# Projected pairwise products on 8 cores: one head load, pair 0 stored by feature, AW in three loads, A doubled for 13 pairs

**Profiler page.** The page is one execution under the profiler, slowest core; times in us unless marked ns, Lnnn a source line. Parts: engine busy times, 40 slices in busy tenths (PEclk is TensorE's granted clock), DMA queues, the critical chain, the costliest instruction groups (busy, mean ns, idle before and its releaser), DMA issues.

```text
span 59.0 us, 323 instructions; the slowest of 8 cores (57.4 to 59.0 us)
## 1 busy us (share of the span) xinstructions
PE 4.3 (7%) x128; PEld 3.7 (6%) x128; DVE 35.5 (60%) x17; POOL 0.2 (0%) x4
## 2 busy tenths in 40 slices
PE   0030062960000000000000000000000000000000
PEld 0020042950000000000000000000000000000000
DVE  0038409999999999999999999999400000000000
POOL 1000000000000000000000000000000000000000
DMA  0699799499999999999999999999999999999800
GB/s 0 196 247 129 210 383 417 196 378 400 406 350 333 361 372 345 345 350 350 345 328 356 356 356 361 350 339 345 339 356 367 350 361 345 339 356 350 345 39 11
DMA packets 3025, 18.37 MB, mean 311 GB/s; under 512 B 336, under 2 KB 592, under 8 KB 1104
## 3 DMA queue, kind: packets, MB, share of 16 engines
q10 hardware_dynamic: 2448, 16.78, 80.0%
q1 hardware_dynamic: 576, 1.57, 10.3%
HBM read 1.57 MB, written 16.78 MB: 311 GB/s over the span
## 4 chain that ended last, share of the span: by engine, by line
DVE 52%; DMA 10%; DVEq 4%; PE 2%; SPq 1%; issue 0%
DVE products_sb L112 52%; DMA aw_sb<-aw_near 10%; DVEq L42 4%; PE ps_proj L99 2%; SPq L70 1%; SPq L69 1%
## 5 line engine op out<-in xcount | busy, mean ns | idle before, releaser
L112 DVE TENSOR_TENSOR products_sb<-ps_proj,head_sb 128x2048 f32<-128x2048 f32 (+2 forms) x17 | 35.5, 2156 | 6.4 <-PE ps_proj L99 6.2
L99 PE MATMUL ps_proj<-aw_sb 64*64 64x64 f32 x120 | 3.8, 315 | 5.1 <-DMA aw_sb<-aw_near 4.0
L99 PEld LDWEIGHTS ps_proj<-aw_sb 64*64 64x64 f32 x120 | 3.4, 220 | 5.5 <-DMA aw_sb<-aw_near 4.2
L99 PE MATMUL ps_proj<-head_sb 64*64 64x64 f32 x8 | 0.5, 339 | 3.4 <-DMA head_sb<-head 3.4
L99 PEld LDWEIGHTS ps_proj<-head_sb 64*64 64x64 f32 x8 | 0.3, 203 | 3.4 <-DMA head_sb<-head 3.4
L140 POOL MEMSET const-bfloat16-1.0<- 128x1 bf16 x1 | 0.1, 101 | 0.0
L140 POOL MEMSET const-uint8-127<- 128x1 uint8 x1 | 0.1, 101 | 0.0
L140 POOL MEMSET const-float32-0.0<- 128x1 f32 x1 | 0.1, 98 | 0.2 <-issue 0.2
L140 POOL MEMSET const-float32-1.0<- 128x1 f32 x1 | 0.1, 98 | 0.0
## 6 DMA issues: line engine op xcount, KB each, us to landing
products<-products_sb ACTq DMA_DIRECT2D x15, 1024.0 KB, 12.5
aw_sb<-aw_far SPq DMA_DIRECT2D x1, 768.0 KB, 7.8
products<-products_sb ACTq DMA_DIRECT2D x1, 768.0 KB, 5.8
head_sb<-b_rest SPq DMA_DIRECT2D x1, 384.0 KB, 3.6
products<-products_sb ACTq DMA_DIRECT2D x1, 256.0 KB, 6.0
head_sb<-head SPq DMA_DIRECT2D x1, 192.0 KB, 2.6
aw_sb<-aw_near SPq DMA_DIRECT2D x1, 192.0 KB, 6.2
```

Source lines behind the costliest of these rows:

```text
L99: last = nc.tensor.matmul(ps_proj[half * ROWS:(half + 1) * ROWS, q, h, k * E:(k + 1) * E], a, w, start=True, stop=True)
L112: nc.vector.tensor_tensor(products[:, a:z].rearrange("p (h g e) -> p h g e", h=2, e=E), proj.to_broadcast(shape), b.to_broadcast(shape), A ...
```

**Timings so far.**

| what | before |
|---|---|
| time, median of 2 runs | 60.9 us (60.88 to 60.92) |
| profiled execution, its own time | 60.82 us |
| its span, slowest core | 59.0 us (cores 57.4 to 59.0) |
| VectorE busy | 35.5 us (60%), 17 instructions |
| TensorE busy | 4.3 us (7%), 128 matmuls |
| GpSimd busy | 0.2 us |
| DMA over the span | 18.37 MB, 311 GB/s |
| queue of the stores | 2448 packets, 16.78 MB, 80.0% of 16 engines |
| queue of the loads | 576 packets, 1.57 MB, 10.3% of 16 engines |

**Task.**

```python
proj = jnp.einsum('bfe,fde->bfd', inputs_A, W)          # A, B: 512 x 32 x 64, W: 32 x 64 x 64, f32
p = proj[:, :, None, :] * inputs_B[:, None, :, :]       # 512 x 32 x 32 x 64
return p.reshape(B_, F_ * F_, E_)
```

**Patch.** Four things are changed. The head load holds A and W of pair 0 and all of B (576 KB). Pair 0 is cut by its feature h instead of along B, so that each piece has one feature and 1024 elements per partition. AW is loaded in three parts: near (pairs 1 and 2, 128 KB) at once, mid (pairs 3 to 7, 320 KB) once the first product is ready, far (pairs 8 to 15, 512 KB) once the second is. For mid and far, GpSimd copies A twice side by side, so that one matmul with 128 columns of A fills both partition halves of PSUM: two matmuls a pair in place of four.

```diff
-PIECES = [(0, 0, HEAD_G), (0, HEAD_G, G)] + [(j, 0, G) for j in range(1, PAIRS)]
-GROUPS = (range(0, 1), range(1, 4), range(4, 8), range(8, 16))
+PIECES = ([(0, 0, 1, 0, G), (0, 1, 2, 0, G)]
+          + [(j, 0, 2, 0, G) for j in range(1, PAIRS)])
+HEAD, NEAR, MID, FAR = range(0, 1), range(1, 3), range(3, 8), range(8, 16)
+GROUPS = (HEAD, NEAR, MID, FAR)
+MID_AFTER, FAR_AFTER = 1, 2
...
         @block.sync
         def _(sp):
-            in_head = AW + HEAD_G * E
-            sp.dma_start(head_sb[:, 0:in_head], head[:, :]).then_inc(head_loaded, 16)
-            sp.dma_start(head_sb[:, in_head:], b_rest[:, :]).then_inc(b_rest_loaded, 16)
-            sp.dma_start(aw_sb[:, 0:NEAR, :], aw_near[:, :, :]).then_inc(aw_near_loaded, 16)
-            sp.dma_start(aw_sb[:, NEAR:, :], aw_far[:, :, :]).then_inc(aw_far_loaded, 16)
+            sp.dma_start(head_sb[:, :], head[:, :]).then_inc(head_loaded, 16)
+            sp.dma_start(near_sb[:, :, :], near[:, :, :]).then_inc(near_loaded, 16)
+            sp.wait_ge(products_ready, MID_AFTER)
+            sp.dma_start(mid_sb[:, :, :], mid[:, :, :]).then_inc(mid_loaded, 16)
+            sp.wait_ge(products_ready, FAR_AFTER)
+            sp.dma_start(far_sb[:, :, :], far[:, :, :]).then_inc(far_loaded, 16)
             sp.wait_ge(stored, 16 * len(PIECES))
...
+        @block.gpsimd
+        def _(pool):
+            def double(twice, once, pairs):
+                a = once[:, :, 0:ROWS].rearrange("p j (o r) -> p j o r", o=1)
+                nc.gpsimd.tensor_copy(
+                    twice[:, :, :, :],
+                    a.to_broadcast([P, len(pairs), 2, ROWS])).then_inc(a_doubled, 1)
+
+            pool.wait_ge(mid_loaded, 16)
+            double(mid_twice, mid_sb, MID)
+            pool.wait_ge(far_loaded, 16)
+            double(far_twice, far_sb, FAR)
...
+            def both_halves(q, k, twice, aw):
+                for h in range(2):
+                    rows = slice(h * E, (h + 1) * E)
+                    last = nc.tensor.matmul(
+                        ps_proj[:, q, h, k * E:(k + 1) * E],
+                        twice[rows, k, :, :].rearrange("p o r -> p (o r)"), aw[rows, ROWS:AW],
+                        start=True, stop=True)
+                return last
...
+            pe.wait_ge(head_loaded, 16)
+            quadrants(0, 0, head_sb[:, 0:AW]).then_inc(proj_ready, 1)
+            pe.wait_ge(near_loaded, 16)
+            for k in range(len(NEAR)):
+                last = quadrants(1, k, near_sb[:, k, :])
+            last.then_inc(proj_ready, 1)
+            pe.wait_ge(a_doubled, 1)
+            for k in range(len(MID)):
+                last = both_halves(2, k, mid_twice, mid_sb[:, k, :])
+            last.then_inc(proj_ready, 1)
+            pe.wait_ge(a_doubled, 2)
+            for k in range(len(FAR)):
+                last = both_halves(3, k, far_twice, far_sb[:, k, :])
+            last.then_inc(proj_ready, 1)
```

More of the change, by code:

```diff
@@ L11, with projected_pairwise_products @@
 E = 64
-PSUM_BANK = 512
 G = 16
-HEAD_G = 4
 PAIRS = 16
 ROWS = 64
-PIECES = [(0, 0, HEAD_G), (0, HEAD_G, G)] + [(j, 0, G) for j in range(1, PAIRS)]
-GROUPS = (range(0, 1), range(1, 4), range(4, 8), range(8, 16))
+AW = ROWS + E
+PSUM_BANK = 512
+PIECES = ([(0, 0, 1, 0, G), (0, 1, 2, 0, G)]
[3 more added lines that the diff above has]
+MID_AFTER, FAR_AFTER = 1, 2
 def piece_spans():
     spans, at = [], 0
-    for _, g0, g1 in PIECES:
-        spans.append((at, at + 2 * (g1 - g0) * E))
+    for _, h0, h1, g0, g1 in PIECES:
+        spans.append((at, at + (h1 - h0) * (g1 - g0) * E))
         at = spans[-1][1]
     return spans
-def projected_pairwise_products(nc, head, b_rest, aw_near, aw_far, out):
+def projected_pairwise_products(nc, head, near, mid, far, out):
     SPANS = piece_spans()
-    NEAR = aw_near.shape[1]
-    AW = ROWS + E
     with ExitStack() as ctx:
@@ L82, in _, with quadrants @@
         @block.tensor
         def _(pe):
[L84 to L102, removed]
+            def quadrants(q, k, aw):
+                for h in range(2):
+                    rows = slice(h * E, (h + 1) * E)
+                    for half in range(2):
+                        last = nc.tensor.matmul(
+                            ps_proj[half * ROWS:(half + 1) * ROWS, q, h, k * E:(k + 1) * E],
+                            aw[rows, 0:ROWS], aw[rows, ROWS:AW], start=True, stop=True)
+                return last
@@ L104, in _, with multiply @@
+            last.then_inc(proj_ready, 1)
         @block.vector
         def _(dve):
-            def multiply(n, q, k):
-                _, g0, g1 = PIECES[n]
+            def multiply(n):
+                j, h0, h1, g0, g1 = PIECES[n]
+                q = [j in pairs for pairs in GROUPS].index(True)
+                k = j - GROUPS[q].start
                 a, z = SPANS[n]
-                shape = [P, 2, g1 - g0, E]
-                proj = ps_proj[:, q, :, k * E:(k + 1) * E].rearrange("p h (o e) -> p h o e", o=1)
+                shape = [P, h1 - h0, g1 - g0, E]
+                proj = ps_proj[:, q, h0:h1, k * E:(k + 1) * E].rearrange("p h (o e) -> p h o e", o=1)
@@ L111, in multiply @@
                 b = head_sb[:, AW + g0 * E:AW + g1 * E].rearrange("p (o g e) -> p o g e", o=1, e=E)
                 nc.vector.tensor_tensor(
-                    products[:, a:z].rearrange("p (h g e) -> p h g e", h=2, e=E),
+                    products[:, a:z].rearrange("p (h g e) -> p h g e", h=h1 - h0, e=E),
                     proj.to_broadcast(shape), b.to_broadcast(shape),
                     ALU.mult).then_inc(products_ready, 1)
[L117 to L127, removed]
+            dve.wait_ge(proj_ready, 1)
@@ L130 @@
+            for n, (j, h0, h1, g0, g1) in enumerate(PIECES):
+                if n == 0:
+                    dve.wait_ge(head_loaded, 16)
+                if j == NEAR.start:
+                    dve.wait_ge(proj_ready, 2)
+                elif j == MID.start:
+                    dve.wait_ge(proj_ready, 3)
+                elif j == FAR.start:
+                    dve.wait_ge(proj_ready, 4)
+                multiply(n)
 def kernel(r_inputs_A, r_inputs_B, L0_rec_W):
@@ L152 @@
         A_cols = A_core.reshape(ROWS, PAIRS, 2, E).transpose(2, 3, 1, 0).reshape(P, PAIRS, ROWS)
-        AW = np.concatenate([A_cols, W_cols], axis=2)
+        aw = np.concatenate([A_cols, W_cols], axis=2)
         B_rows = B_core.reshape(ROWS, 2, G * E).transpose(1, 0, 2).reshape(P, G * E)
         arrays.append({
-            "head": np.ascontiguousarray(np.concatenate([AW[:, 0], B_rows[:, :HEAD_G * E]], axis=1)),
-            "b_rest": np.ascontiguousarray(B_rows[:, HEAD_G * E:]),
-            "aw_near": np.ascontiguousarray(AW[:, 1:1 + near]),
-            "aw_far": np.ascontiguousarray(AW[:, 1 + near:])})
+            "head": np.ascontiguousarray(np.concatenate([aw[:, 0], B_rows], axis=1)),
+            "near": np.ascontiguousarray(aw[:, NEAR.start:NEAR.stop]),
+            "mid": np.ascontiguousarray(aw[:, MID.start:MID.stop]),
+            "far": np.ascontiguousarray(aw[:, FAR.start:FAR.stop])})
     results = run_bass_kernel_spmd(nc, arrays, core_ids=list(range(CORES))).results
@@ L165 @@
         flat = np.asarray(r["products"]).reshape(-1)
-        for (j, g0, g1), (a, z) in zip(PIECES, spans):
-            y[c, :, j, :, :, g0:g1] = (flat[a * P:z * P].reshape(2, ROWS, 2, g1 - g0, E)
-                                       .transpose(1, 2, 0, 3, 4))
+        for (j, h0, h1, g0, g1), (a, z) in zip(PIECES, spans):
+            y[c, :, j, h0:h1, :, g0:g1] = (flat[a * P:z * P].reshape(2, ROWS, h1 - h0, g1 - g0, E)
+                                           .transpose(1, 2, 0, 3, 4))
     return y.reshape(batch, F * F, E)
```

26 lines of the change are left out of this document (16 added, 10 removed).

**After the run.** Slower: a run takes 1.8% more time than it did.

The changed kernel takes 62.05 us (median of 11 runs, 61.71 to 62.54) against 60.92 us before (10 runs): a ratio of 1.018, 95% interval 1.015 to 1.021, or 1.1 us slower. The profiled execution took 62.23 us with spans of 59.0 to 60.5 us, core 0 the slowest; its instructions fell from 323 to 221.

What follows compares the result with a forecast made beforehand. The prediction took the stores to bound the kernel: with 2.62 MB moved by 12 us as before, nothing won or lost, the span stays near 59.0 us and the time near 60.8 us, range 60.0 to 61.6 us.

Steps and rivals of the forecast that it cites:

- The stores bound the kernel, and the bytes moved before their stream is full set the end.: Whole kernel: stores run at 354 GB/s from 15 to 55 us; bytes moved before their stream is continuous set the end.
- 2.62 MB moved by 12 us, nothing won or lost.: First 12 us: the changed kernel moves 2.62 MB, as core 3 did before, so the time neither falls nor rises.
- The sum: First 12 us: 0.72 MB loaded plus 4.6 us at 414 GB/s of mixed loads and stores, giving 2.62 MB.
- The first product at 6.95 us, its store flowing from about 7.4.: Pair 0: head landed at 5.2 us, 0.55 us of TensorE, 1.2 us multiply; product at 6.95, store flowing from 7.4.
- The strongest way to the other side: Start, slowest core: head lands as late as 6.1 us, all slides by 0.9 us, time 61.7 us.
- The hole at 10.5 to 12 us: Start, core 3: 131 GB/s while pair 1 waited for its near load; the change was to remove this.
- VectorE's wait at pair 3: Pair 3: VectorE may wait about 1 us, free because over 1.5 MB of stores are queued.
- The wider matmuls and GpSimd's copies do nothing for the time.: Mid and far pairs: with the held-back loads, they may make VectorE wait about 1 us at pair 3, which is free.
- an empty stretch ahead: Before the first store: it needs the whole 576 KB head, estimated landed at 5.2 us, earlier than 6.13 before.

**Why the prediction was wrong.**

The prediction was 60.8 us in a range of 60.0 to 61.6, within 2% of the kernel before; the kernel took 62.05 us, a ratio of 1.018. The ratio lies within 2%, but the time lies outside the range.

The main cause of the slower time is that the mid and far loads are held back. With them issued at once and nothing else changed, the changed kernel took 59.41 us in place of 62.05; with the hold put alone into the kernel before, that kernel took 62.18 us in place of 60.94. In the first 8 us core 3 of the old kernel moved 1.43 MB of loads and no stores, and the changed one 0.72 MB of loads and no stores. The 0.85 MB that are held back then run in the time of the stores, which keep the DMA engines at a share of 1.01 from 15 to 55 us. The prediction priced the hold at nothing.

Point by point:

- **The stores bound the kernel, and the bytes moved before their stream is full set the end.** Right as to the hold, and not the whole. From 15 to 55 us core 3 moves 354 GB/s before and 357 after. Against the kernel with loads at once, the deficit in bytes at 15 us gives 2.7 us where 2.64 were measured. Against the kernel before the deficit is about the same, 64 GB/s over 15 us, and only 1.1 us were lost: the doubling gave time back at the end, which a count of bytes at the start doesn't see.
- **2.62 MB moved by 12 us, nothing won or lost.** This is the step that failed, and with it the hold put at no cost. Core 3 moved 132 GB/s x 12 = 1.58 MB and core 0 moved 146 x 12 = 1.75 MB. With the loads issued at once core 3 moved 218 x 12 = 2.62 MB, the very figure, with a first store that was issued 0.27 us later. The sum gave the first stores 4.6 us of full flow that they did not have. It also never asked what the old kernel's DMA engines did between the issue of its first store, at 4.51 us on core 3, and that store's first packet, at 8.06. They carried loads, the far load among them. That was free time, and the hold gave it away.
- **The first product at 6.95 us, its store flowing from about 7.4.** The product was in time: the first store is issued at 6.99 on core 0, the slowest, and at 6.2 to 7.9 over the eight cores. The flow was not. In the window 8 to 8.8 us core 0 has no packet of a store, and in 8.8 to 9.2 it has its first 8. From issue to first packet are 1.7 to 2.3 us over the cores, not 0.45. With the loads issued at once they are 0.83 to 1.01 us, so about 1.2 us of this wait is due to the hold too, whose mid load is issued at the same moment as the first store. The Trainium skill, DMA: Bandwidth & Descriptors, section "Latency and other measured facts", states about 600 ns to the first byte for a DMA of such a queue. The stores of these traces took longer: 0.83 to 1.01 us with no load issued beside them, and 1.7 to 2.3 us with one.
- **The strongest way to the other side: the head lands as late as 6.1 us on the slowest core, and the time is 61.7.** Its time came close, its cause was not this. The head landed at 6.06 us on core 3, whose span was 59.7 us; the slowest core, core 0 with 60.5 us, had it at 5.17 us, as forecast.
- **The hole at 10.5 to 12 us is removed.** True on core 3 (403 GB/s in place of 131), not on core 0, where the stretch has 202 GB/s.
- **VectorE's wait at pair 3 is free.** Right in kind and larger than said: 2.20 us on core 3 where 1 was forecast, while the DMA share is 0.98 to 1.05 on all cores from 12 to 15 us. With GpSimd's copies and the wide matmuls taken out and the hold kept, the wait on the slowest core fell to 0.48 us and the kernel became slower, 62.90 us.
- **The wider matmuls and GpSimd's copies do nothing for the time.** Wrong, and it hid part of the loss. With all loads at once the kernel takes 61.02 us without doubling (ratio 0.998) and 59.41 with it (0.975); the pair with the hold is 62.90 us (1.030) and 62.05 (1.018). It is TensorE's number of instructions that costs: 26 matmuls that nothing waits for, added to the 59.41 us kernel, brought the time to 61.73 us (1.010). They also brought back a 16 KB instruction fetch through the DMA engines, which is the likely link.
- **One head load and pair 0 by feature put an empty stretch ahead.** They delay the issue of the first store, but this costs nothing that can be measured: with these two, no doubling and all loads at once the kernel took 61.02 us against 61.26 before, interval 0.993 to 1.003.

In ratios to the kernel before: the hold alone 1.025, the hold with one head load and pair 0 by feature 1.030, with the doubling too 1.018; without the hold, one head load and pair 0 by feature 0.998, with the doubling too 0.975. The change is one loss of some 4% and one gain of some 2%, and the gain came from a part that looked idle.

What stays open: why a fetch of about 1 us leaves one engine up to 2 us behind, and what the doubling's gain with the hold, about 0.7 us against 1.4 without it, consists of. With all loads at once one DMA engine works alone at the end for 1.4 us without doubling and for 0.2 us with it (the last stretch with at most two packets under way at once, mean of the eight cores), which is most of that gain. With the hold it lasts 0.3 us in both, and nothing read here accounts for the 0.7. It also bears on what the hold costs: put alone into the kernel before, it took away 0.69 MB by 15 us (227 in place of 273 GB/s), an estimate of 1.9 us at 355 GB/s, and shortened the lone stretch from 1.7 to 0.6 us; 1.2 us were measured.

**What to carry to other kernels.**

When stores bound a kernel, count the bytes that its DMA engines move before the first store's packets appear, not before the first store is issued. Loads that move in that stretch are cheap, and a load held back from it is paid in the time of the stores: here 0.85 MB held back cost 1.2 us put into the kernel before and 2.6 us in the changed one. A load issued at the same moment as the first store also delays that store's packets. At the end of such a kernel look for a DMA share of 0.06, one engine alone, and then for what may have burdened one engine, such as the fetch of a long program of instructions. Cutting instructions on an engine that is 7% busy paid 1.4 us here.

**What the runs showed that was not expected.**

- How long a store's first packet takes from its issue depends on what loads are issued beside it. It was 0.83 to 1.01 us in the three kernels that issue all loads at the start behind one head load. It was 1.7 to 2.3 us where a load is issued on the other queue at the same moment as the store, and 1.4 to 2.2 us with the hold put alone into the kernel before. In the kernel before it was 2.7 to 3.5 us: there the first store is issued at 4.5 to 5.1 us with 0.9 to 1.2 MB of loads still under way. Why it is so long there is not shown, as up to 0.58 MB under way didn't delay the store of the first group.
- One 16 KB instruction fetch, 0.9 to 1.7 us on one DMA engine, goes with 1.4 to 2.1 us of the kernel's time when no load is held back: ratios to the kernel before of 0.998 where matmuls of the program bring it and 1.010 where ones that nothing waits for do, against 0.975 without it. With the loads held back the difference is 0.7 us, and hardly any time is left at the end in which one engine works alone (0.3 us in the mean with and without the packet). The Trainium skill, Runtime: NRT & Kernel Launch, section "Instruction fetch mechanics", states that the instructions are refilled in blocks of 16 KiB over a DMA queue and that crossing a block's boundary is mostly hidden. The traces agree with the size, one packet of 16 KB. The kernels with this packet were slower here than their counterparts without it, and the measurement decides; that the fetch is what costs is inferred.
- No run shows TensorE's clock playing a part. On core 3 the granted clock was 0.52 on average from 15 us on in the kernel before, about its lower level of 1.2 GHz, after TensorE's last work at 12.8 us. It was 1.00 in the changed kernel, where that work ended at 20.3 us. The stores moved 354 and 357 GB/s. The kernels of 59.41 and 61.73 us both had 1.00 on all cores.
